# Two of the gate's four branches loaded with channels first

## What was changed

The branches are numbered anew: long FIR and delta output make the first pair, short FIR and values the second (`PLACED` maps them to the rows of the weights; the floors and the second layer's weights are laid out to match, and the second pair's rows of the first layer are loaded in four pieces). In the projections the values and the short FIR's output are stored in a second form too, with channels first, in the new tensor `vT_d`, straight from `sil` and `short`; ScalarE writes `sil[:, 4:6]` of the next window, and GpSimd `short`, only after those stores have landed. In the fused stage each tile loads its part of `vT_d` into `chT` (ring of 7, two loads of 128 KB), which is the moving operand for the second pair; the four transposes and the copy of that pair are gone. `br` still receives all four branches.

```diff
+PLACED = (1, 2, 0, 3)
...
     def branch(self, n, t):
-        return (self.qkv_d[3], self.fir_d, self.delta_d, self.qkv_d[2])[n][t * P:(t + 1) * P, :]
+        return (self.fir_d, self.delta_d, self.qkv_d[3], self.qkv_d[2])[n][t * P:(t + 1) * P, :]
...
                     tokens_out(t, 3)
                     tokens_out(t, 5)
+                    done(sp, s_si, t, 5)
+                    sp.dma_start(K.vT_d[1].rearrange("k p t -> p k t")[:, :, t * WIN:(t + 1) * WIN],
+                                 sil[:, 4:6, :]).then_inc(s_vto.sem, 16)
...
                                  tm[:, t % 2, :, 3, :]).then_inc(s_tmo[t % 2].sem, 16)
+                    sp.wait_ge(s_sh.sem, s_sh.at(t))
+                    sp.dma_start(K.vT_d[0].rearrange("k p t -> p k t")[:, :, t * WIN:(t + 1) * WIN],
+                                 short[:, :, :]).then_inc(s_sho.sem, 16)
...
+            sp.wait_ge(s_vto.sem, s_vto.at(WINS - 1))
+            sp.wait_ge(s_sho.sem, s_sho.at(WINS - 1))
...
-                if m // 2 < 2 and t >= 1:
-                    act.wait_ge((s_qto, s_kto)[m // 2].sem, (s_qto, s_kto)[m // 2].at(t - 1))
+                if t >= 1:
+                    out = (s_qto, s_kto, s_vto)[m // 2]
+                    act.wait_ge(out.sem, out.at(t - 1))
...
                     pool.wait_ge(s_ts.sem, s_ts.at(t - 1))
+                    pool.wait_ge(s_sho.sem, s_sho.at(t - 1))
...
-        bT5 = K.sb(st, "bT5", [P, RT, 2, H, P])
+        bT5 = K.sb(st, "bT5", [P, RT, H, P])
+        chT = K.sb(st, "chT", [P, RC, H, P])
...
+                if (t := tile(u, 1)) is not None:
+                    after(sp, s_m1, t, RC)
+                    for n in range(2):
+                        src = K.vT_d[n].rearrange("k (x d) t -> d (k x) t", d=D)[:, :, tokens(t)]
+                        sp.dma_start(chT[half_of(n), t % RC, :, :], src).then_inc(s_ch[t % RC].sem, 16)
...
-            def keep_branches(t, k):
-                act.wait_ge(s_tx.sem, s_tx.at(t, k + 1))
+            def keep_branches(t):
+                after(act, s_tx, t)
                 after(act, s_m1, t, RT)
-                act.activation(bT5[:, t % RT, k, :, :], pX[:, :, :], ACT.Copy).then_inc(s_ex.sem, 1)
+                act.activation(bT5[:, t % RT, :, :], pX[:, :, :], ACT.Copy).then_inc(s_ex.sem, 1)
...
-                if (t := tile(u, HEAD)) is not None:
-                    pe.wait_ge(s_ex.sem, s_ex.at(t, 1))
-                    branches(t, 1)
                 if (t := tile(u, GATE)) is not None:
                     after(pe, s_ex, t)
                     after(pe, s_ad, t, 1)
-                    for k in range(2):
-                        i = pe.matmul(pM[:, :, :], w1b[:, k, :], bT5[:, t % RT, k, :, :], start=(k == 0), stop=False,
-                                      skip_group_check=True)
+                    landed(pe, s_ch, t)
+                    for k, x in enumerate((bT5[:, t % RT, :, :], chT[:, t % RC, :, :])):
+                        pe.matmul(pM[:, :, :], w1b[:, k, :], x, start=(k == 0), stop=False, skip_group_check=True)
...
     K.qkv_d = K.dram("qkv_d", [4, TOK, C])
+    K.vT_d = K.dram("vT_d", [2, KT, P, TOK])
```

More of the change, by code:

```diff
@@ L291, in projections @@
         s_pz, s_pair, s_sq, s_qno = p.sig(), p.sig(), p.sig(WINS, KT), p.dma()
-        s_qto, s_kto = p.dma(WINS), p.dma(WINS)
+        s_qto, s_kto, s_vto, s_sho = p.dma(WINS), p.dma(WINS), p.dma(WINS), p.dma(WINS)
         s_q, s_qe, s_qo = p.sig(), p.sig(), p.dma()
@@ L837, in delta_gate_mix @@
     NGR, NHG = N // GT, N // B
-    RB, RT = 9, 3
+    RB, RT, RC = 9, 3, 7
+    PAIRS = (slice(1, 3), slice(0, 4, 3))
     BEHIND = GC + 2
@@ L862, in delta_gate_mix @@
         floor = K.sb(st, "floor", [P, NG])
+        floor0 = K.sb(st, "floor0", [P, NG])
         onorm = K.sb(st, "onorm", [P, 1])
@@ L911, in delta_gate_mix @@
         s_ks, s_x, s_mx, s_eu, s_ku, s_st, s_au, s_ot = ([p.sig(T) for _ in range(NP)] for _ in range(8))
-        s_w, s_c, s_half = p.dma(1, 11 + 3 * NBR), p.sig(1, 2), p.sig(1, 2 + 4)
-        s_m, s_ma, s_tw0 = p.sig(1, 1 + H), p.sig(1, 1 + H), p.sig(1, 6 + B)
+        s_w, s_c, s_half = p.dma(1, 10 + 4 * NBR), p.sig(1, 2), p.sig(1, 2 + 4)
+        s_m, s_ma, s_tw0 = p.sig(1, 1 + H), p.sig(1, 1 + H), p.sig(1, 9 + B)
         s_ld = [p.dma(len(range(n, N, RB)), NBR) for n in range(RB)]
+        s_ch = [p.dma(len(range(n, N, RC)), 2) for n in range(RC)]
         s_xt, s_x2o, s_h2o, s_hl = p.ring(N), p.ring(N), p.ring(N), p.dma(NHG, KT)
-        s_sq, s_bm, s_sm, s_tx, s_ex, s_m1, s_ad, s_ge, s_l = (p.sig(N), p.sig(N), p.sig(N), p.sig(N, 2), p.sig(N, 2), p.sig(N),
+        s_sq, s_bm, s_sm, s_tx, s_ex, s_m1, s_ad, s_ge, s_l = (p.sig(N), p.sig(N), p.sig(N), p.sig(N), p.sig(N), p.sig(N),
                                                               p.sig(N), p.sig(N), p.sig(N))
@@ L1006, in on_sp @@
                 chunks_in(g)
-            sp.dma_start(w1m[0:D, 0, :], a["gW1"][C:C + D, :]).then_inc(s_w.sem, 16)
+            sp.dma_start(w1m[0:D, 0, :], a["gW1"][C + 3 * D * PLACED[0]:C + 3 * D * PLACED[0] + D, :]).then_inc(s_w.sem, 16)
             for n in range(NBR):
-                r = C + 3 * D * n
+                r = C + 3 * D * PLACED[n]
                 if n:
@@ L1013, in on_sp @@
                     sp.dma_start(w1s[:, n, s, :], a["gW1"][r + (s + 1) * D:r + (s + 2) * D, :]).then_inc(s_w.sem, 16)
-            sp.dma_start(w1b[:, :, :], a["gW1"][C + 3 * NBR * D:, :].rearrange("(k p) n -> p k n", p=P)).then_inc(s_w.sem, 16)
+            for n in range(NBR):
+                r = C + 3 * NBR * D + D * PLACED[n]
+                sp.dma_start(w1b[(n % 2) * D:(n % 2 + 1) * D, n // 2, :], a["gW1"][r:r + D, :]).then_inc(s_w.sem, 16)
             sp.dma_start(w1h[:, :, :], a["gW1"][0:C, :].rearrange("(k p) n -> p k n", p=P)).then_inc(s_w.sem, 16)
@@ L1019, in on_sp @@
             sp.dma_start(temp[:, :], a["temp"][0].partition_broadcast(P)).then_inc(s_w.sem, 16)
-            sp.dma_start(floor[:, :], a["floor"][0].partition_broadcast(P)).then_inc(s_w.sem, 16)
+            sp.dma_start(floor0[:, :], a["floor"][0].partition_broadcast(P)).then_inc(s_w.sem, 16)
             for n in range(2):
@@ L1111, in on_act @@
                 if (t := tile(u, HEAD)) is not None:
-                    keep_branches(t, 0)
+                    keep_branches(t)
                 if s + 1 < T:
@@ L1116, in on_act @@
                     keep_update(t, 0)
-                if (t := tile(u, HEAD)) is not None:
-                    keep_branches(t, 1)
                 roots(u)
@@ L1195, in constants @@
                 dve.reciprocal(temp[:, :], temp[:, :]).then_inc(s_tw0.sem, 1)
-                dve.tensor_scalar(floor[:, :], floor[:, :], 1e-7, 0.1, ALU.max, ALU.min).then_inc(s_tw0.sem, 1)
+                for k, n in enumerate(PAIRS):
+                    by_head = [x[:, :].rearrange("p (h n) -> p h n", h=H) for x in (floor0, floor)]
+                    dve.tensor_scalar(by_head[1][:, :, 2 * k:2 * k + 2], by_head[0][:, :, n], 1e-7, 0.1, ALU.max,
+                                      ALU.min).then_inc(s_tw0.sem, 1)
                 dve.tensor_scalar(wo, wo, onorm[:, 0:1], None, ALU.mult).then_inc(s_tw0.sem, 1)
-                dve.wait_ge(s_tw0.sem, s_tw0.at(0, 4))
+                dve.wait_ge(s_tw0.sem, s_tw0.at(0, 5))
                 for x, y in ((w2, w2t), (b2, b2t)):
-                    dve.tensor_tensor(y[:, :, :], x[:, :].unsqueeze(1).broadcast_to([P, H, NBR]),
-                                      temp[:, :].unsqueeze(2).broadcast_to([P, H, NBR]), ALU.mult).then_inc(s_tw0.sem, 1)
+                    for k, n in enumerate(PAIRS):
+                        dve.tensor_tensor(y[:, :, 2 * k:2 * k + 2], x[:, n].unsqueeze(1).broadcast_to([P, H, 2]),
+                                          temp[:, :].unsqueeze(2).broadcast_to([P, H, 2]), ALU.mult).then_inc(s_tw0.sem, 1)
                 for b in range(B):
@@ L1431, in statistics_read, with branches @@
                         pe.wait_ge(s.sem, s.at(min(g, NGR - 1), k))
-            def branches(t, k):
+            def branches(t):
                 for h in range(H):
-                    i = pe.transpose(pX[:, h, :], br[:, t % RB, k, h, :, :].rearrange("p n d -> p (n d)"), K.ident[:, :])
+                    i = pe.transpose(pX[:, h, :], br[:, t % RB, 0, h, :, :].rearrange("p n d -> p (n d)"), K.ident[:, :])
                 i.then_inc(s_tx.sem, 1)
@@ L1449, in on_pe @@
                     latest(s_eh1, (t - 1) // B, NHG)
-                    branches(t, 0)
+                    branches(t)
                 if (t := tile(u, NORM + 2)) is not None:
```

## The program it belongs to

```python
q = _short_conv(x @ Wq, qc_w); k = _short_conv(x @ Wk, kc_w); v = _short_conv(x @ Wv, vc_w)   # causal, 4 taps, then silu
delta_o, _ = _delta_rule(tr(q), tr(k), tr(v), beta)
branches = [_fir(v, fir_s), _fir(v, fir_l), delta_o, v]        # 3 taps, 31 taps, delta rule, the values
# the gate, for every token and head (x here is the modulated, normed hidden row)
stats = lambda p: concat(mean, root mean square, max of p, each broadcast to 64)
head_in = concat([hb] + [stats(p) for p in branches] + list(branches))       # 256 + 4*192 + 4*64
w = softmax((gelu(head_in @ W1 + b1) @ W2 + b2) / clip(temp), -1)
w = maximum(w, clip(eps_floor)); w = w / w.sum(-1)
o = sum(w[..., i:i + 1] * branches[i] for i in range(4))
o = o * rsqrt((o * o).mean(-1) + 1e-5) * onorm_w
x = x + ga * (o.reshape(b, l, 256) @ Wo)          # then a second norm and the routed experts
```

## The kernel as it stood

| | before |
|---|---|
| median of 3 runs (lowest, highest) | 1975.97 us (1974.67, 1981.94) |
| the profiled execution: its time, its span | 1967.17 us, 1965.4 us |
| busy, share of the span: TensorE, its weight loads, VectorE, ScalarE, GpSimd | 70%, 51%, 71%, 52%, 25% |
| granted TensorE clock, mean | 0.809 |
| transposes of branches (L1435) | 512, 298 ns each, 88.2 us busy |
| copies to `bT5` (L1095) | 128, 597 ns each, 76.4 us busy |
| moved by DMA | 266.55 MB in 459097 packets, 136 GB/s |
| store of two channel blocks of a window, 512 KB (`qk_d<-sil`) | 3.7 us to landing |
| load of one branch of a tile, 128 KB (`br<-qkv_d`) | 3.0 us to landing |

### One profiled run, no edit

One profiled execution on the slowest core, in us unless ns is written; L12 is line 12 of the kernel. 1 busy time (PEld: TensorE's weight loads), 2 busy tenths in 40 slices (PEclk: granted clock), 3 DMA queues, 4 the chain that ended last, 5 costly groups with the idle time before them and its releaser, 6 DMA issues. The chain is left out here.

```text
span 1965.4 us, 46097 instructions
## 1 busy us (share of the span) xinstructions
PE 1382.1 (70%) x17598; PEld 1004.8 (51%) x17598; DVE 1393.2 (71%) x3157; ACT 1016.3 (52%) x1945; POOL 485.3 (25%) x373
## 2 busy tenths in 40 slices
PE   3688887888028516999999999999998972004950
PEld 2354455555028505766677666676766552003840
DVE  3688888888099932467777777777777756996146
ACT  0567666676013200256777777777778850003740
POOL 0244455445200000002111111111112210005776
PEclk8898888988568755599999999999998955556985
DMA  7344434443996571665555556555534110602776
GB/s 112 102 153 139 142 131 161 161 140 127 163 221 149 147 186 38 163 160 131 144 143 147 146 147 146 147 147 147 147 99 116 51 57 11 214 0 74 193 212 208
DMA packets 459097, 266.55 MB, mean 136 GB/s; under 512 B 237825, under 2 KB 441729, under 8 KB 458369
## 3 DMA queue, kind: packets, MB, share of 16 engines
q1 hardware_dynamic: 425040, 226.62, 43.3%
q0 software_dynamic: 6288, 20.98, 4.0%
q10 hardware_dynamic: 27552, 16.00, 3.7%
HBM read 151.07 MB, written 112.43 MB: 134 GB/s over the span
## 5 line engine op out<-in xcount | busy, mean ns | idle before, releaser
L1060 POOL TENSOR_TENSOR pr<-br,wk 128x1024 f32<-128x1024 f32 x64 | 135.7, 2120 | 761.5 <-DVE two L1311 597.6
L450 DVE SCALAR_TENSOR_TENSOR acc<-proj,cw,acc 128x512 f32<-128x512 f32 x288 | 271.1, 942 | 58.7 <-ACT acc L414 50.7
L517 PE MATMUL pP<-hT,wqkv 128*128 128x512 f32 x384 | 216.8, 694 | 65.1 <-ACT acc L414 50.5
L1859 ACT ACTIVATE hgT<-pT,scT 128x128 f32<-128x128 f32 x128 | 51.3, 453 | 185.6 <-PE pT L1839 185.6
L804 PE MATMUL pf<-vwin,band 128*96 128x88 f32 x512 | 79.3, 334 | 91.7 <-DMA band<-taps_d 91.7
L517 PEld LDWEIGHTS pP<-hT,wqkv 128*128 128x128 f32 x384 | 74.5, 215 | 131.3 <-issue 56.6
L1477 PE MATMUL pM<-bT,w1b 128*128 128x512 f32 x256 | 135.6, 657 | 0.0
L1160 DVE SCALAR_TENSOR_TENSOR xx<-pU,nrk,kv 128x128 f32<-128x128 f32 x256 | 77.4, 344 | 79.7 <-PE pU L1368 75.3
L804 PEld LDWEIGHTS pf<-vwin,band 128*96 128x96 f32 x512 | 78.4, 198 | 92.5 <-issue 48.6
L1368 PEld LDWEIGHTS pU<-state,kq 64*64 64x64 f32 x2048 | 85.0, 148 | 51.7 <-issue 48.5
L1095 ACT ACTIVATE bT<-pX 128x512 f32<-128x512 f32 x128 | 76.4, 597 | 64.7 <-PE pX L1435 64.5
(11 more groups left out here) (252 smaller groups left out, 3626.6 us busy)
## 6 DMA issues: line engine op xcount, KB each, us to landing
qkv_d<-tm SPq DMA_DIRECT2D x48, 512.0 KB, 3.0
qk_d<-sil SPq DMA_DIRECT2D x32, 512.0 KB, 3.7
kv<-qkv_d SPq DMA_DIRECT2D x128, 128.0 KB
br<-qkv_d SPq DMA_DIRECT2D x128, 128.0 KB, 3.0
xw<-in_x SPq DMA_DIRECT2D x16, 512.0 KB, 4.9
hT_d<-hT SPq DMA_DIRECT2D x16, 512.0 KB, 4.3
band<-taps_d SPq DMA_DIRECT2D x128, 64.0 KB, 2.1
qT<-qk_d SPq DMA_DIRECT2D x64, 128.0 KB
```

What stands on the lines that cost most here:

```text
L450: dve.scalar_tensor_tensor(acc[:, m % 2, :], proj[:, m, at:at + WIN], cw[:, m, tap:tap + 1], acc[:, m % 2, :], ALU.mult, ALU.add).then_inc ...
L517: i = pe.matmul(pP[:, m % 2, :], wqkv[:, k, m // 2, (m % 2) * P:(m % 2 + 1) * P], hT[:, t % 2, k, :], start=(k == 0), stop=(k == KT - 1))
L1060: pool.tensor_tensor(pr[:, :, :, :, :].rearrange("p k h n d -> p (k h n) d"), groups(t), wk[:, t // GT % 2, t % GT, :, :, :].rearrange("p ...
```

## Timing with the edit

The edit cost 0.68% of the run time.

The change makes the kernel slower by less than a per cent: 1989.99 us in the median of 13 runs (1982.09 to 2000.27) against 1976.09 us in the median of 13 runs of before, a ratio of 1.0068 with a 95% interval of 1.0042 to 1.0094. The profiled execution took 1983.44 us, with a span of 1981.7 us against 1965.4 us, so the two traces show the difference: 16.3 us.

What follows compares the result with a forecast made beforehand. The prediction took TensorE as the limit of the fused stage. From 1975.97 us it subtracted 31 us for the removed transposes and added 3 us for the projections, giving 1948 us, with a range of 1926 to 1971 us.

Steps and rivals of the forecast that it cites:

- TensorE is the limit in the fused stage: Fused stage: TensorE, busy 302.79 of 320 us, sets the pace; dropping four transposes saves 0.49 us per step, 31 us.
- The two loads per tile: Fused stage: loads replacing the transposes are issued four steps before they are read, slots long free; no cost.
- The values' store: Projections: its landing, 3.7 us in the table, comes close to the buffer's next write; 0.2 us per window taken.
- the 3 us allowed for: Projections: total cost of the added stores, 0.2 us in each of sixteen windows, 3 us in all.
- The short FIR now starts some 6 us later: Projections: GpSimd waits for its store to land; some 6 us of delay fits in its 12.93 us of idle time.
- The way to the other side: Projections: both landings bind every window, 48 us lost against 31 us gained, 1993 us; slower by over 0.5% had chance 0.08.

## Review

### Why the prediction was wrong

The prediction was 1948 us, faster by 1.4%; the change made the kernel slower by 0.7%. The main cause is that GpSimd's short FIR, which must now wait until its last output has been stored, runs some 5.5 us later in the projections' windows (from the second of 16 on) and so over VectorE's normalisation, whose operations went from a median of 408 to 1190 ns. With a second slot for the FIR's output in the changed kernel, and nothing else different, they took 407 ns in the median, and the kernel 1939.81 us, 0.9837 of the kernel before (0.9772 to 0.9902).

- *TensorE is the limit in the fused stage, and without the second four transposes each of 64 steps is 0.49 us shorter, 31 us in all.* Right: the fused stage went from 917.4 to 884.6 us, 32.8 us less, and to 882.7 us with the two slots.
- *The two loads per tile that come in their place cost nothing.* Right as far as the trace tells: DMA rose from 0.57 to 0.71 of its time in a stretch of the stage, and none of the 128 products on `chT` names a load as its releaser.
- *The values' store lands close to the time when ScalarE writes the buffer again, 0.2 us a window.* Right inside the windows, and even a little high (the row read for it, at 218.41, fills `vs`, but stands behind the same wait): in the changed kernel ScalarE never waited for that store (in one window it wrote again 4.56 us after the store's issue). With the second slot, which keeps this store and its wait, ScalarE waited for it twice, 3.1 us in all, and a window took 26.7 us as before. But with the second slot the projections still ended 7.4 us later than before, 5.9 us of it in the drain behind the last window, more than the 3 us allowed for.
- *The short FIR now starts some 6 us later, but GpSimd had been idle for 12.93 us, so the delay fits.* This is the step that failed. The delay was sized well (5.5 us), and TensorE did not wait for the FIR before 522 us, at the end of the stage (in one window GpSimd ended at 462.49, and the transposes of its output began at 467.30). What failed is the reading of the idle time as free room: the 3 us allowed for the projections measured 46.5 us. The FIR had ended 1.28 us before the normalisation began; a delay of over 1.28 us puts the two on top of each other, and GpSimd's operations hold VectorE's up. The window went from 26.7 to 29.1 us. Putting a similar wait alone into the kernel before, without one byte of traffic (GpSimd starts the FIR only when the window's Gram blocks have been stored), gave 30.3 us a window and 1.0335 of the time (1.0264 to 1.0407).
- *The way to the other side: both new landings bind in every window, 3 us a window, 48 us against 31 us gained, 1993 us.* The time came out close to this, and the sum too: the projections ended 46.5 us later. That is chance, as the mechanism was another one. Only GpSimd's landing counted, and inside the windows nothing waits for the FIR's output, but for 0.6 us in the last one. Behind that window TensorE does wait for it: its next transposes of that output start 8.2 us after the last Gram store's issue, against 3.0 us before. With the FIR cut to one tap, GpSimd still waited 327.3 us for its stores, and the changed kernel ended 25.8 us under the kernel before with the same cut (1893.03 against 1918.81 us).

The account of the 16.3 us between the traces: 46.5 us more in the projections (36.0 us of it between the first and the last window, 1.8 us ahead of them, and 8.7 us behind them, 5.2 us of that with TensorE's wait for the late FIR), 3.1 us more in the long FIR's stage, 32.8 us less in the fused stage, 0.5 us less in the rest. The 3.1 us stay open: in the traces of the two kernels and the four runs that stage took from 197.7 to 202.1 us without a pattern that follows the change (197.7 us with the two slots, 201.8 us in the kernel before with the FIR cut).

### What to carry to other kernels

GpSimd's idle time was no free room here, because at the new place VectorE had work that GpSimd holds up: before one of the two is moved, look at what the other does at its new place and at the gap between them (here 1.28 us against a shift of 5.5 us). A store added from a working buffer turns the next write of that buffer into a wait for a landing, so give the buffer a second slot along with the store: that slot turned a ratio of 1.0068 into 0.9837.

### What the runs showed of the hardware

The size of the hold-up was not expected. The timeline of VectorE, taken piece by piece, shows the four operations of the normalisation in one window of the changed kernel:

```profile
457.38 0.41 DVE L497 TENSOR_SCALAR xn<-xw,mv 128x256 f32<-128x256 f32 x1
457.71 1.13 DVE L497 TENSOR_SCALAR xn<-xw,mv 128x256 f32<-128x256 f32 x1
458.76 1.42 DVE L497 TENSOR_SCALAR xn<-xw,mv 128x256 f32<-128x256 f32 x1
460.10 1.20 DVE L497 TENSOR_SCALAR xn<-xw,mv 128x256 f32<-128x256 f32 x1
```

The first takes the 0.41 us of an undisturbed one, though a GpSimd operation is recorded until 457.56 (spans on GpSimd are rough). The other three start within 0.1 us of a GpSimd operation (457.64, 458.77 and 460.11, of 1.05, 1.26 and 1.04 us) and end 0.15 us after that one does. That is what one sees if each is held for about one whole GpSimd operation. The Trainium skill says this in "SBUF — State Buffer", section "Who interferes with whom", of a VectorE instruction in a 2-port mode: it and GpSimd share a port pair that the one that issues first holds for a whole instruction while the other blocks fully, and `tensor_scalar` is among the operations that can enter such a mode. The trace agrees with the hold of a whole instruction, with 1.13, 1.42 and 1.20 us in place of 0.41; in which mode the four ran, no run here shows.

The convolutions are hit too: 942 ns in the mean with the whole short FIR beside them, 790 ns with it cut to one tap. The same section of the Trainium skill names VectorE instructions with two inputs in SBUF, which these are, as contending with a GpSimd instruction that reads SBUF; the two means agree. Not every operation of VectorE is hit: the 64 statistics instructions of the changed kernel (`bn<-xw`, one 128x256 input each) took between 401 and 429 ns, though in the window of the timeline GpSimd worked beside them from 449.28 (448.96 to 450.36). Where GpSimd's run is laid decides which operations pay: in the changed kernel the normalisation paid 34.5 us, and the convolutions got 12.5 us back.
